# A step-by-step recurrence in fp32: one product of 64 weight columns in place of two of 32, and the sigmoid table loaded ahead of the loop

**Profile.** One profiled execution on the slowest core, in us unless ns is written; L12 is line 12 of the kernel. 1 busy time (PEld: TensorE's weight loads), 2 busy tenths in 40 slices (PEclk: granted clock), 3 DMA queues, 4 the chain that ended last, 5 costly groups with the idle time before them and its releaser, 6 DMA issues. The chain is left out here.

```text
span 5601.3 us, 119229 instructions
## 1 busy us (share of the span) xinstructions
PE 4174.5 (75%) x49534; PEld 2268.9 (41%) x49534; DVE 2885.4 (52%) x3622; ACT 2052.4 (37%) x3728; POOL 311.3 (6%) x281
## 2 busy tenths in 40 slices
PE   1779877887888778878887655448999999755554
PEld 0334433343334334433433224445666666323232
DVE  5554556455545554555455274227777777521111
ACT  0443344334433443344344240004444444333332
POOL 1001000100010001000100120000000000000000
PEclk9889989998899899889999875559999999965555
DMA  6000000000000000000000230000000000000000
GB/s 116 7 13 9 5 13 9 12 5 13 9 12 5 13 9 12 5 13 9 5 12 9 46 81 3 4 4 8 11 7 7 7 7 11 1 0 15 15 15 15
DMA packets 48929, 80.58 MB, mean 14 GB/s; under 512 B 25275, under 2 KB 33603, under 8 KB 48547
## 3 DMA queue, kind: packets, MB, share of 16 engines
q1 hardware_dynamic: 44899, 63.58, 5.4%
q0 software_dynamic: 3648, 10.90, 0.9%
HBM read 49.09 MB, written 25.37 MB: 13 GB/s over the span
## 5 line engine op out<-in xcount | busy, mean ns | idle before, releaser
L448 PE MATMUL ps<-conv_hi,cw_glu_hi 128*128 128x512 f16 x2048 | 790.3, 386 | 68.7 <-DVE conv_lo L642 68.7
L449 PE MATMUL ps<-conv_lo,cw_glu_hi 128*128 128x512 f16 x2048 | 790.5, 386 | 0.0
L450 PE MATMUL ps<-conv_hi,cw_glu_lo 128*128 128x512 f16 x2048 | 788.1, 385 | 0.0
L537 ACT ACTIVATE conv_th<-ps,cw_bglu 128x512 f32<-128x512 f32 x256 | 175.9, 687 | 1071.3 <-PE ps L450 1071.3
L1644 PE MATMUL ps<-rn_yx,fw_vw 128*32 128x32 f32 x4096 | 331.4, 252 | 315.7 <-ACT rn_yx L1655 313.5
L628 DVE STREAM_TRANSPOSE conv_zw<-conv_zs 128x2048 f32<-128x2048 f32 x128 | 473.2, 3697 | 149.3 <-ACT conv_zs L504 149.3
L651 DVE TENSOR_SCALAR conv_th<-conv_th 128x512 f32<-128x512 f32 x256 | 109.3, 427 | 781.2 <-ACT conv_th L537 780.8
L429 PE MATMUL ps<-conv_zw,cw_toep 64*32 64x64 f32 x16384 | 361.7, 258 | 180.0 <-issue 139.8
L504 ACT ACTIVATE conv_zs<-ps,cw_bwin 128x512 f32<-128x512 f32 x512 | 330.1, 685 | 346.5 <-DVE conv_zw L632 246.2
L429 PEld LDWEIGHTS ps<-conv_zw,cw_toep 64*32 64x32 f32 x16384 | 329.3, 135 | 253.9 <-issue 253.7
L411 PE MATMUL ps<-conv_u,cw_win_hi 128*32 128x512 f16 x2048 | 229.5, 437 | 225.4 <-ACT conv_zs L504 204.2
(11 more groups left out here) (332 smaller groups left out, 6656.1 us busy)
## 6 DMA issues: line engine op xcount, KB each, us to landing
conv_xio<-in_x_dram SPq DMA_DIRECT2D x32, 512.0 KB, 5.4
prep_xall<-in_x_dram SPq DMA_DIRECT2D x8, 1024.0 KB, 29.4
conv_tokens<-conv_xio POOLq DMA_DIRECT2D x16, 512.0 KB, 4.4
aw_x<-conv_tokens SPq DMA_DIRECT2D x8, 1024.0 KB, 22.8
attn_residual<-tn_res SPq DMA_DIRECT2D x32, 256.0 KB, 3.0
at_tin<-attn_residual SPq DMA_DIRECT2D x32, 256.0 KB, 3.7
out_dram<-aw_x SPq DMA_DIRECT2D x8, 1024.0 KB, 9.1
prep_rows<-kernel_rows SPq DMA_DIRECT2D x16, 256.0 KB, 6.7
```

The costliest lines, as they stand in the source:

```text
L448: pe.matmul(o, w.glu_hi[:, k, col], t.hi[:, k, tok], start=(k == 0), stop=False)
L449: pe.matmul(o, w.glu_hi[:, k, col], t.lo[:, k, tok], start=False, stop=False)
L450: mm = pe.matmul(o, w.glu_lo[:, k, col], t.hi[:, k, tok], start=False, stop=(k == CH - 1))
```

**Timings so far.**

| | before |
|---|---|
| median of 3 runs | 5601.82 us |
| profiled execution, span | 5601.3 us |
| recurrence: first to last product | 4940.8 to 5585.5 us |
| TensorE matmul busy, whole span | 4174.5 us (75%) |
| ScalarE busy, whole span | 2052.4 us (37%) |
| VectorE busy, whole span | 2885.4 us (52%) |
| granted TensorE clock, 5100 to 5200 us | 0.50 |

**Reference program.**

```python
Wx = jnp.einsum('bti,hi->bth', x, W)          # then normalised over all tokens
Vt = V.T
def step(yt, wx_t):
    yt = jax.nn.sigmoid(wx_t + yt @ Vt)
    return (yt, yt)
_, ys = jax.lax.scan(step, y0, jnp.swapaxes(Wx, 0, 1))
```

**Patch.** The two products become one over all 64 columns of the weights, with the semaphore on that one, and ScalarE loads the table set that has the sigmoid explicitly, ahead of the loop.

```diff
                         if n % NH == 0:
                             pe.wait_ge(s.x, it * NB + n // NH + 1)
                         pe.wait_ge(s.y, ONE + it * NCH + n)
-                        for k in range(0, C, Q):
-                            mm = pe.matmul(ps[k:k + Q, n % 8, 0:B], f.vw[:, k:k + Q], t.yx[:, n, :], start=True, stop=True)
-                        mm.then_inc(s.pre, 1)
+                        pe.matmul(ps[0:C, n % 8, 0:B], f.vw[:, :], t.yx[:, n, :], start=True, stop=True).then_inc(s.pre, 1)
 
             @block.scalar
             def _(act):
+                act.preload_act_table_set("sigmoid_and_others")
                 act.sem_inc(s.y, ONE)
```

**Effect.** Change in run time: +1.2%.

| | before | after |
|---|---|---|
| median | 5596.91 us (5587.86 to 5602.02, 4 runs) | 5666.75 us (5660.98 to 5669.63, 4 runs) |
| profiled execution, span | 5601.3 us | 5668.0 us |
| recurrence, first to last product | 644.7 us | 716.2 us |
| from the last product's start to the end | 15.8 us | 15.9 us |

The ratio is 1.0123, with a 95% interval of 1.0108 to 1.0137: slower by 70 us. The recurrence alone accounts for it: it is 71.5 us longer, and the stages ahead of it and the store behind it differ by less than 5 us.

What follows compares the result with a forecast made beforehand. The prediction took the recurrence's loop of TensorE's product and ScalarE's sigmoid to bound the kernel's end. 5602 us plus 92 for the wide product minus 17 for the table gave 5677 us, predicted as 5675 us, range 5575 to 5705 us.

Steps and rivals of the forecast that it cites:

- What bounds it: Recurrence: one loop, TensorE's product 0.35 us, ScalarE's sigmoid 0.20 us, hand-overs 0.06 us; VectorE bounds nothing, clock stays 0.50.
- The table: ScalarE, edges of the loop's 16 passes: 1.15 us lost at each; fifteen edges give about 17 us back.
- The product: TensorE, each recurrence step: one 64-column product lengthens it by 0.06 to 0.11 us; 0.09 us taken, 92 us over 1024 steps.
- the 0.05 us: TensorE's wide product: 32 fewer moving columns take 0.05 us or less off 0.47 us, leaving about 0.42 us.
- The overlap: TensorE's two 32-column products: four records within 0.32 us, so the halves must overlap; one wide product cannot.
- The other side: TensorE: issue of four pairs sets 0.32 us; step equal or up to 0.03 us shorter, 5560 to 5585 us; faster 0.25.
- The sum: Whole kernel: 5602 + 92 - 17 = 5677 us, predicted as 5675 us.

**Why the prediction was right, and where its sum was off.**

The change made the kernel slower by 70 us (5596.91 to 5666.75 us, ratio 1.0123, interval 1.0108 to 1.0137), because one product with 64 columns of weights takes 0.087 us longer in each of 1024 dependent steps than two products with 32 columns in different parts of the array. The table load gave back 17 us of the 89 us.

**What bounds it.** The prediction saw one loop of product and sigmoid, with VectorE bounding nothing and the clock staying at its lower level. That held: behind the first product no wait of TensorE or ScalarE in the loop ends on VectorE's work; in the chain of waits of one step only the product grew, from 0.35 to 0.43 us, beside an unchanged 0.20 us for the sigmoid and 0.06 us for the hand-overs, and the granted clock stayed at 0.50, which is 1.2 GHz.

**The table.** Predicted: 1.15 us lost at each of 15 edges of the loop, 17 us back, the first load hidden. With the table load moved alone, the recurrence fell from 644.7 to 627.5 us, which is 17.2 us, and the kernel's ratio was 0.9968 (0.9956 to 0.9979). The load sat between two dependent sigmoids, so 1.15 of its 1.28 us showed. The Trainium skill, page "ScalarE activation tables: per-element evaluation and per-set limits", section "Table sets in the compiler and the runtime", says that the compiler places table loads per block. The trace agrees, taking the loop's body as a block: 16 loads in 16 passes of a body that uses the sigmoid alone, and none in the passes once one load stands ahead of the loop.

**The product.** Predicted: a cost of width, 0.105 us for 32 columns by two lone products (0.68 us with 128 columns, 0.47 us with 64), a step longer by 0.06 to 0.11 us, and 0.09 us taken for the sum. Measured, with the table out of the way: 0.613 us with two narrow products, 0.700 us with the wide one, 0.087 us more. The size of width alone can be read from two kernels with a single product each: 0.593 us with 32 columns and 0.700 us with 64, which is 0.107 us for 32 more columns. Of these 0.003 us are the sigmoid's, which took 64 channels and not 32, and the 0.104 us left are close to the 0.105 us of the lone products. An fp32 product has two weight loads here, so that is 0.052 us for 32 columns in each, if the whole of it is put down to the loads.

The other 0.020 us (0.016 us without the sigmoid's part) is a term for which the prediction had nothing: the second product, though it overlaps, is not free, and the wide one saves it. 0.107 - 0.020 = 0.087 us. Part of it shows in the chain of waits, whose piece for the product is 0.03 us longer than the group of matmul records with two products (0.35 against 0.32 us), and 0.01 us longer with one, narrow (0.33 against 0.32 us) or wide (0.43 against 0.42 us).

The wide group came out at 0.42 us as forecast, though no row stood behind the 0.05 us that the prediction took off for the moving columns. By its own 0.42 and 0.32 us the step would have grown by 0.10 us. It took 0.09 us and gave no reason, and that this came so near is partly luck. This term of the sum, 92 us, measured 716.2 - 627.5 = 88.7 us.

**The overlap.** The prediction argued that the two halves must overlap, from how close together their records stand. What showed it is a kernel with the same four records, in which the second product was moved into the columns of the first: its step is 0.700 us, as with the wide product, where it is 0.613 us with the halves apart. In the same columns, then, two products of 32 columns take as long as one of 64. That it is the weight loads that follow each other there fits the wide product, which has only two matmuls and is as slow, but no run separates loads from matmuls. The Trainium skill, page "TensorEngine Tiling (Array Packing)", section "Key Properties", says that different tiles of the array can load weights and multiply in parallel, and that each tile is tied to its own PSUM partitions. These runs agree, with 0.020 us a step for the second tile. It also names a drain when the tiling changes; nothing in these steps changes it, so no run here shows that.

**The other side.** The strongest rival was that the issue of four pairs of load and matmul sets the 0.32 us of the narrow group, with an end at 5560 to 5585 us. One narrow product alone, with two pairs, fills the same 0.32 us, so the issue of four does not set it. The rival had a true part, the 0.020 us above, which would have been worth 20 us over 1024 steps; the price of width is five times that. Its own sum does not come out either: 0.03 us in 1024 steps is 31 us, which leads to 5554 us and not 5560 us, and no row gave the 0.03 us. The range went down to 5575 us, which takes in only the rival's upper part, and the two lone products already spoke against it.

**The sum.** 5602 + 92 - 17 = 5677 us was rounded to 5675 us; the kernel took 5666.75 us, 10 us under the sum. Some 3 us of these are the product's term (92 against 88.7), and 5 us are the start: with its fourth run the median before is 5596.91 us, not 5601.82 us. The other 2 us are less than the runs of one kernel differ by (5660.98 to 5669.63 us).

**The weight load's price.** The Trainium skill, page "TensorE: Matmul & The Clock Gate", section "LDWEIGHTS (loading the stationary operand)", puts a load at its columns divided by 1.2, in ns, whatever the number of rows. For 32 columns that is an estimate of 27 ns, or 0.053 us for two loads. The traces agree that the rows do not count: 32 more columns cost 0.105 us with 64 rows (the two lone products) and 0.104 us with 128. But that is twice the estimate, at a granted clock of 0.50; the measured number decides.

**What to carry to other kernels.**

In a chain of small dependent products, read the cost of one from its weight load as well as from its moving columns: with 32 sequences moving, in fp32 and at a granted clock of 0.50, going from 32 to 64 columns of weights added 0.107 us to a step with a single product. Splitting the output channels into slices that land in different 32-column parts of the array costs more instructions and 0.020 us for the second, and saves most of that; a fused instruction that looks simpler can be slower. A table load inside a loop is worth its place only where it is hidden: look for it between two dependent instructions of ScalarE, and move it ahead of the loop. What it costs there is the distance of the two instructions around it less one usual step.

**What the runs showed of the hardware.**

- Four loads of 32 columns in the same part of the array take as long as two of 64: 0.29 us for the loads and 0.42 us for the matmuls in both. The four matmuls of 32 moving columns in the one, against two in the other, added about 0.005 us: the steps are both 0.700 us, with a sigmoid of 0.186 us in the one and 0.191 us in the other.
- Only the lower clock was measured in the recurrence. Ahead of it, in the kernel before, single loads of 128 columns took 0.34 us where the granted clock was 0.50 (4821 to 4822 us) and 0.19 us where it was 1.00 (4825 to 4826 us). So the price of width should be smaller at the higher level; by how much in a chain like this, no run shows.

```profile
4821.62 0.34 PEld L1512 LDWEIGHTS ps<-aw_x,aw_mean 128*128 128x128 f32 x1 [0.52 <-issue]
...
4825.30 0.19 PEld L1512 LDWEIGHTS ps<-aw_x,aw_mean 128*128 128x128 f32 x1 [0.24 <-issue]
```

- An edge with a table load takes the same time whatever the product beside it: 1.76 us from sigmoid to sigmoid at thirteen edges and 1.78 us at two, in both kernels. So the load's price falls as the step grows: 1.15 us with a step of 0.613 us, 1.06 us with a step of 0.700 us. All of the loop's branch hides in both once the load is gone.
- Two products of 16 columns took 0.580 us a step against 0.613 us for two of 32: at this size 16 columns fewer in each bring 0.033 us (0.006 us of it the shorter sigmoid), and not half of the 0.107 us that 32 columns cost in a single product.
